# List steps between the tiles of a Chebyshev layer, its first tile's products ahead of the marked rows, and a later wait for a norm's root

### What is the reference?

```python
h = jnp.maximum(_layernorm(x, axis=-1), 0.0)
x = x + _L0_gnn_ref(h, edge_index, ...)      # graph convolution
h = jnp.maximum(_layernorm(x, axis=-1), 0.0)
x = x + _L1_gnn_ref(h, ...)                  # tensor product over edges
h = jnp.maximum(_layernorm(x, axis=-1), 0.0)
x = x + _L2_gnn_ref(h, ...)                  # Chebyshev, below
h = jnp.maximum(_layernorm(x, axis=-1), 0.0)
x = x + _L3_gnn_ref(h, ...)                  # two relational layers

def _cheb_conv(x, src, dst, norm, W0, W1, b):
    def prop(h):
        return jax.ops.segment_sum(h[src] * norm[:, None], dst, num_segments=x.shape[0])
    out = x @ W0
    tx1 = prop(x)
    out = out + tx1 @ W1
    return out + b
...
h = _cheb_conv(x, src, dst, norm, W1_0, W1_1, b1)
h = _layer_norm(h, gamma, beta)
h = jnp.where(h >= 0, h, NEG_SLOPE * h)
out = _cheb_conv(h, src, dst, norm, W2_0, W2_1, b2)
```

### Which lines change?

In the front block, VectorE makes code groups 5 to 8 (before: only group 5) between the moments of the norm and the wait for its root. In the Chebyshev block the list steps leave the splits of both convolutions and are called one part at a time after a tile's row, after rows 1, 2, 3, 4 and 6 of the first convolution and 0 and 1 of the second. GpSimd's copies of the list begin two tiles later with four instead of three per tile. ScalarE rounds the counts of tile t+1 before it waits for VectorE's use of tile t. TensorE computes the first tile's own product and its products with the counts before the products of the marked rows.

```diff
-            FIRST = 5
+            FIRST, AHEAD = 5, 9
...
-            for g in range(FIRST, FIRST + 1):
+            for g in range(FIRST, AHEAD):
                 codes(g)
             dve.wait_ge(rooted, 1)
...
-            for g in range(FIRST + 1, SETS_OF_COLS):
+            for g in range(AHEAD, SETS_OF_COLS):
...
-            per = -(-lists // BINS)
+            per = -(-lists // (BINS - 2))
...
-                if u == BINS:
+                if u == BINS + 2:
                     pool.wait_ge(list_step, LIST_STEPS)
                     pool.wait_ge(v.meta_in, 16)
-                if u >= BINS:
-                    for k in range(t * per, min(lists, (t + 1) * per)):
+                if u >= BINS + 2:
+                    for k in range((t - 2) * per, min(lists, (t - 1) * per)):
                         copy_list(k)
...
                 low_part(0, m)
-                if m == 3:
-                    list_order()
...
+            list_parts = {1: list_bounds, 2: list_passed, 3: list_ranks, 4: list_places, 6: list_codes, BINS: list_sums, BINS + 1: list_words}
...
                 if conv == 1:
-                    dve.wait_ge(few_kept, 2)
-                    list_places()
-                    low_part(1, 0)
-                    low_part(1, 1)
-                    list_codes()
-                    low_part(1, 2)
-                    low_part(1, 3)
-                    list_sums()
-                    low_part(1, 4)
-                    list_words()
-                    for t in range(5, BINS):
+                    for t in range(BINS):
                         low_part(1, t)
...
+                    if u == 4:
+                        dve.wait_ge(few_kept, 2)
+                    if u in list_parts:
+                        list_parts[u]()
...
+            def round_counts(m):
+                if m >= 2:
+                    act.wait_ge(rest_set, m - 1)
+                    act.wait_ge(exact_set, m - 1)
+                act.activation(rounded[:, m % 2, :], by_src[:, m, :], ACT.Copy).then_inc(rounded_set, 1)
+
+            round_counts(0)
             for conv in range(2):
                 for t in range(BINS):
-                    if conv == 0:
-                        act.activation(rounded[:, t % 2, :], by_src[:, t, :], ACT.Copy).then_inc(rounded_set, 1)
                     act.wait_ge(projected, conv * BINS + t + 1)
                     act.activation(high[:, t, :], ps[:, t % 4, :], ACT.Copy, scale=v.dinv_cheb[:, t:t + 1]).then_inc(high_set, 1)
                     if conv == 0:
+                        if t + 1 < BINS:
+                            round_counts(t + 1)
...
                 pe.wait_ge(v.weights_in[2 * conv], 32 if conv == 0 else 16)
+                pe.wait_ge(scaled, base + BINS // 2 + 1)
+                own(conv, 0)
                 if conv == 0:
                     pe.wait_ge(few_total, 1)
                     pe.wait_ge(few_made, 3)
                     pe.matmul(ps[:, 4, 0:1], before_m, marked_total, start=True, stop=True).then_inc(before_ready, 1)
+                pe.wait_ge(scaled, base + BINS)
+                pe.wait_ge(exact_set, BINS)
+                neighbours(0)
+                if conv == 0:
                     pe.wait_ge(picked, 2)
...
-                pe.wait_ge(scaled, base + BINS)
...
-                pe.wait_ge(exact_set, BINS)
                 for t in range(BINS + 1):
...
-                        for k in range(KT):
-                            pe.matmul(ps[:, g, :], hT[:, k, t * P:(t + 1) * P], v.weights[:, 2 * conv, k, :], start=(k == 0), stop=(k == KT - 1))
-                        for m in range(BINS):
-                            pe.matmul(ps[:, g + 1, :], counts[:, m, t * P:(t + 1) * P], high[:, m, :], start=(m == 0), stop=False)
-                            pe.matmul(ps[:, g + 1, :], counts[:, m, t * P:(t + 1) * P], low_rows[m], start=False, stop=False)
+                        if t >= 1:
+                            own(conv, t)
+                            neighbours(t)
```

More of the change, by code:

```diff
@@ L1397, in step, with list_bounds @@
                 dve.wait_ge(list_step, steps[0])
-            def list_order():
+            def list_bounds():
                 dve.wait_ge(list_no_set, 1)
@@ L1406, in list_order, with list_passed @@
                 step(dve.tensor_tensor(low_end, low_end, v.pair_start[:], ALU.add))
+            def list_passed():
                 for out_, bounds in ((low, v.pair_start[:]), (low_seen, low_end)):
@@ L1411, in list_order, with list_ranks @@
                 step(dve.tensor_tensor(low, low, low_seen, ALU.subtract))
+            def list_ranks():
                 step(dve.memset(ones_pairs, 1.0))
@@ L1544, in _, with own, neighbours @@
         def _(pe):
+            def own(conv, t):
+                for k in range(KT):
+                    pe.matmul(ps[:, 2 * (t % 2), :], hT[:, k, t * P:(t + 1) * P], v.weights[:, 2 * conv, k, :], start=(k == 0), stop=(k == KT - 1))
+            def neighbours(t):
+                for m in range(BINS):
+                    pe.matmul(ps[:, 2 * (t % 2) + 1, :], counts[:, m, t * P:(t + 1) * P], high[:, m, :], start=(m == 0), stop=False)
+                    pe.matmul(ps[:, 2 * (t % 2) + 1, :], counts[:, m, t * P:(t + 1) * P], low_rows[m], start=False, stop=False)
             for conv in range(2):
```

### What did one profiled run look like?

One profiled execution on the slowest core, in us unless ns is written; L12 is line 12 of the kernel. 1 busy time (PEld: TensorE's weight loads), 2 busy tenths in 40 slices (PEclk: granted clock), 3 DMA queues, 4 the chain that ended last, 5 costly groups with the idle time before them and its releaser, 6 DMA issues. The chain is left out here.

```text
span 1524.5 us, 19896 instructions
## 1 busy us (share of the span) xinstructions
PE 1406.5 (92%) x5533; PEld 787.4 (52%) x5540; DVE 1037.5 (68%) x2020; ACT 610.4 (40%) x1506; POOL 829.7 (54%) x1004
## 2 busy tenths in 40 slices
PE   5897789979999999998889899899999989999997
PEld 3674225656666666667346456344344444444443
DVE  8767997538888988887555732599833438994344
ACT  2346875346777777774510111453000036310000
POOL 3877760338777777771000024346777715576774
PEclk9999999989999999999989999899999989999999
DMA  7000000035444444447600030238987723797786
GB/s 275 25 26 28 27 26 18 7 100 133 119 126 123 126 125 121 127 117 140 248 0 0 0 139 28 90 137 313 353 279 211 208 64 115 249 343 225 210 264 179
DMA packets 141181, 207.58 MB, mean 136 GB/s; under 512 B 72768, under 2 KB 74304, under 8 KB 141120
## 3 DMA queue, kind: packets, MB, share of 16 engines
q0 software_dynamic: 40352, 123.02, 27.2%
q1 hardware_dynamic: 100448, 83.73, 17.4%
q10 hardware_dynamic: 320, 0.07, 0.0%
HBM read 147.83 MB, written 58.93 MB: 136 GB/s over the span
## 5 line engine op out<-in xcount | busy, mean ns | idle before, releaser
L1754 DVE SCALAR_TENSOR_TENSOR counts_by_dst<-ps,comp,counts_by_dst 128x512 f32<-128x512 f32 x336 | 222.3, 744 | 32.8 <-ACT counts_by_src L1800 31.2
L1841 PE MATMUL ps<-basis,h_cols 128*128 128x512 f32 x512 | 224.0, 601 | 1.5 <-PEq L1297 1.5
L1194 ACT ACTIVATE hot_y<-hot,slot 128x128 f32<-128x128 f32 x600 | 182.6, 388 | 0.1
L1091 POOL DMA_INDIRECT h_cols<-up_table,nodes x150 | 145.4, 970 | 43.5 <-issue 21.6
L1256 PEld LDWEIGHTS ps<-hot_y,msg 128*128 128x128 f32 x1200 | 157.7, 197 | 21.2 <-issue 1.4
L1841 PEld LDWEIGHTS ps<-basis,h_cols 128*128 128x128 f32 x512 | 98.7, 193 | 125.1 <-issue 120.4
L1256 PE MATMUL ps<-hot_y,msg 128*128 128x128 f32 x1200 | 160.2, 277 | 0.0
L1142 DVE TENSOR_TENSOR counts_by_dst<-counts_by_dst,ps 128x1024 f32 x76 | 92.8, 1221 | 45.0 <-PE ps L1258 44.4
L1258 PE MATMUL ps<-hot_y,msg 128*128 128x384 f32 x300 | 122.4, 490 | 0.0
L1709 POOL DMA_INDIRECT counts_by_src<-rel_table,list_rows x96 | 91.1, 949 | 52.7 <-issue 24.7
L1099 POOL TENSOR_TENSOR vector_y<-h_cols,slot 128x768 f32<-128x768 f32 x75 | 110.9, 1479 | 3.1 <-DMA h_cols<-up_table,nodes 1.6
(11 more groups left out here) (345 smaller groups left out, 2685.2 us busy)
## 6 DMA issues: line engine op xcount, KB each, us to landing
rel_table<-counts_by_dst SPq DMA_DIRECT2D x16, 1024.0 KB, 5.9
rel_table<-counts_by_dst SPq DMA_DIRECT2D x8, 1280.0 KB, 6.4
rel_table<-weights SPq DMA_DIRECT2D x4, 2048.0 KB, 14.0
basis<-in_L_gnn_basis SPq DMA_DIRECT2D x8, 1024.0 KB, 11.4
rel_table<-counts_by_dst SPq DMA_DIRECT2D x8, 768.0 KB, 3.5
edge_slots<-zeros SPq DMA_DIRECT2D x10, 512.0 KB, 4.7
hidden<-edge_slots SPq DMA_DIRECT2D x76, 64.0 KB, 2.3
weights<-in_L_gnn_W SPq DMA_DIRECT2D x4, 1024.0 KB, 11.1
```

The lines of the kernel that those rows point to most:

```text
L1091: pool.indirect_dma_start(out=G[:, r, q, :], out_offset=None, in_=v.up_table, in_offset=bass.IndirectOffsetOnAxis(ap=nodes[r][:, q:q + 1], ...
L1194: last = act.activation(hot_y[b][:, q, m, :], hot[r][:, q, :], ACT.Copy, scale=slot[r][:, q, 4 + m:5 + m])
L1754: dve.scalar_tensor_tensor(row, ps[:, 4 * (t % 2) + b, :], comp[:, layer, k:k + 1], row, ALU.mult, ALU.add).then_inc(dve_mix, 1)
L1841: last = pe.matmul(ps[:, 4 * (t % 2) + b, :], hT[:, k, t * P:(t + 1) * P], basis[:, b, k, :], start=(k == 0), stop=(k == KT - 1))
```

### How fast was the old version?

| | before |
|---|---|
| time, median of 3 runs | 1523.07 us |
| the profiled execution's own time | 1526.26 us |
| its span | 1524.5 us |
| granted TensorE clock, mean | 0.972 of full |
| busy: TensorE / VectorE / ScalarE / GpSimd | 92% / 68% / 40% / 54% |
| VectorE splitting the first convolution's tiles | 732.1 to 767.9 us |
| VectorE on the first convolution's rows | 787.0 to 851.2 us |
| VectorE on the second convolution's first row | from 895.0 us |

### Did it help?

Faster: a run takes 0.7% less time than it did.

The change took 1513.85 us (median of four runs, 1512.35 to 1514.84) against 1523.28 us before in the same comparison (1523.06 to 1527.85). The ratio is 0.993 with a 95% interval of 0.991 to 0.9951, so the kernel is 0.5 to 0.9% faster: 9.4 us by the medians, 10.7 by the ratio.

The account below looks back on a forecast made before the run. The prediction took three places of the span to change, each with its own limit, and the rest to shift: 1523.07 - 6 - 8 + 6.3 - 0.7 = 1514.7 us. It predicted 1514.5 us, range 1507.5 to 1521.

Parts of the forecast that it names:

- The front, forecast -6: Front block: with three more code groups made first, TensorE's 6.3 us stall for one-hots goes; -6 us.
- the fear that the stall would come back as a late norm: Front block: the norm's shift comes too late for its rows, so the stall's gain is given back.
- The head of the first convolution, forecast -8: First Chebyshev convolution's head: -6.9 idle time filled, -2 products not starting after a pause, +1 waiting for ScalarE's copies; -8 us.
- The list steps behind the rows, forecast +6.3: First convolution's tiles: moved steps stall TensorE 2.3 us behind tile 4, delay the last tile 3.9 behind tile 6; +6.3 us.
- The second convolution, forecast -0.7: Second convolution: the two remaining list steps fit, and early products fill under 1 us; -0.7 us.
- The layers behind were to shift only: The rest of the span, above all the relational layers: only shifts, with no term in the sum.
- The strongest rival, 1526 us: Front and first convolution: late norm shift gives back the front's gain, long steps cost about +11 against -8; 1526 us.

### Why was the prediction right, and where its terms were off?

The main cause of the outcome, 1513.85 us against 1523.28, is idle time of TensorE that went in two places, less idle time that came in a third. The front's 6.3 us stall went: with that part of the change alone the kernel took 1518.68 us against 1525.19. The 6.88 us of idle time at the head of the first convolution went: with TensorE's order and ScalarE's early rounding alone it took 1515.69 against 1525.19. Against that, the two 6.17 us list steps behind the rows of tiles 4 and 6 made TensorE wait 5.85 us more: with those steps put back it took 1507.58 us, 6.3 below the change. The total was forecast at 1514.5 us, and every place and every direction was as forecast.

That the total came within 0.7 us is in part luck. In the traces every term came out more in favour of the change than forecast: about -6.9, -10, +5.9 and -1.2, together -12 where the forecast had -8.4. The errors do not cancel; what closes the gap is that the timed medians give only 9.4 us. The interval of the ratio, 7.5 to 13.7 us, holds both, and against the fourteen other runs of the kernel before (median 1525.19) the change would be worth 11.3. The same terms fit the parts timed alone: the traces give 6.9 us for the front and 10.3 for the order with the early rounding, the ratios 7.5 and 10.1; for all but the long steps the traces give about 18, the ratio 18.1.

- *The front, forecast -6.* The step was that VectorE need not wait for GpSimd's root so soon, that TensorE's stall behind it goes, and that the norm's rows do not come to wait instead. That held. Alone this part measured -6.5 us by the medians, and the start of the first projection is 6.9 us earlier over three traces each. The shift is ready at 71.1 us and first used at 79.3, so the fear that the stall would come back as a late norm was unfounded.
- *The head of the first convolution, forecast -8.* This term was mis-sized: it measured -10.1 us, and -9.6 in the kernel with the long steps put back, which has the same head. Its three parts were right: -6.9 for the idle time (6.88 went), -2 for small products that do not start after a pause (5.71 to 3.62 us), +1 for a wait for ScalarE's copies (0.77 came). What it left out is the pause of 0.84 us ahead of the sixteen small products, which also went, and the small product of the count, 0.28 us shorter. The 64 projections took 29.71 us and not 30.38, but with the same work they take 29.7 to 30.6 over the six traces, with the old order and the new, so these 0.67 us are not shown to come from the change.
- *What brings the head's gain.* The prediction named both the tile's own product in the idle time and the list steps taken out of the split. The two do not add: the order and the early rounding alone shorten the head by 8.8 us, the moved lists alone by 5.7, both together by 9.6 to 10.1. The moved lists bring only 0.8 to 1.3 us that the rest does not.
- *The list steps behind the rows, forecast +6.3.* Right in its mechanism: transposes stand one tile's products behind the row, so about 2 us of lateness is free, then a step of 6.17 us makes TensorE wait. Forecast 2.3 us at one transpose and 3.9 at the last tile; measured 2.41 and 9.02 - 5.58 = 3.44, together 5.85. With only the lists moved the time did not change (ratio 1.0002): -5.7 at the head and +6.0 in the tiles. VectorE sets this cost: from the first to the last row it takes 64.03 us in both kernels with all steps moved, however fast TensorE's products between them were.
- *The second convolution, forecast -0.7.* Measured -1.2 in the trace of the change (112.57 us from row 0 to row 0 against 107.93 is +4.64, less 5.85), and -1.5 in the two other kernels with the new order. The two list steps behind its first rows, one of 6.16 us, cost nothing: the eight rows take 58.15 us, before 58.18. An idle time of 1.66 us ahead of the four-row products went, and 0.77 us of waiting for ScalarE came.
- *What the sum does not hold.* The layers behind were to shift only. They are 1.1 us shorter from row 0 of the second convolution to the end (628.4 us against 629.5), at the start of the last layer, where TensorE comes out of a 6.62 us pause and its first products take 1.5 us less. The granted clock differs there (last section), and the change touches no work there; whether it belongs to the kernel or to the one execution that was traced is open.

The traces of before and after alone would have given 13.9 us for this change, where the timed runs give 9.4: the profiled execution of before was 3.0 us above its median. A sum of terms should be held against the timed runs, and a trace against more than one other trace.

The strongest rival, 1526 us, wanted two things: the front's gain given back because the norm's shift comes too late, and about 11 us of cost from the two long steps. Neither happened: the shift is ready 8.2 us ahead of its first use, and the steps cost 5.85 us.

### What carries over to other kernels?

A side step that is put behind a row is free while it is shorter than the engine's idle time at that row plus the slack of the row's reader, less the lateness carried in. In the first convolution the idle time is 2.4 us and the slack 2.3 (a row is done at 809.33 us and its transposes start at 811.64 in the kernel before): steps of up to 3.6 us cost nothing, and one of 6.17 with 0.9 carried in comes by this estimate to a wait of 2.4 us, where 2.41 was measured. In the second convolution, with 4.6 us of idle time, a step of 6.16 us cost nothing. Where another engine sets the pace of a stage, as the projections do in the second split, the same long steps cost nothing; move such work to that stage and leave the balanced one alone. When two parts of a change aim at the same wait, run each alone: here 8.8 and 5.7 us made about 10 and not 14.5.

### What did the hardware show that I had not expected?

The scatter of one kernel follows the granted clock of TensorE. The 14 runs of the kernel before that the experiments share have mean granted clocks and times like these:

```
clock  us
0.977  1523.17
0.975  1524.80
0.974  1525.58
0.971  1527.50
0.970  1527.63
0.964  1533.91
```

Thirteen thousandths of clock go with 10.7 us, as much as the whole gain of this change by its ratio. The kernel with the front alone spreads in the same way, from 1516.07 us at 0.978 to 1521.51 at 0.973.

How much of a stretch is run at the low level (1.2 GHz) after a pause also differs between traces of the same work. The front of the whole change and of the kernel with the front alone is the same code. Behind the same pause of 1.22 us, these two show:

```profile
132.72 1.89 PE L710 MATMUL ps<-zero_b 128*128 128x512 bf16 x8 [1.22 <-ACT payload_rest L591]
```
```profile
132.67 3.57 PE L710 MATMUL ps<-zero_b 128*128 128x512 bf16 x8 [1.22 <-ACT payload_rest L591]
```

The granted clock from 90 to 137 us is 1.00 in the first and 0.90 in the second, and the products of the counts start 1.4 us apart, at 134.6 and 136.0 us. So it is at the start of the last layer. TensorE has stood 6.62 us, and its first eight projections take, in the kernel before and in the kernel after,

```profile
1239.04 3.65 PE L1816 MATMUL ps<-ident,h_rows 128*128 128x128 f32 x16 [6.62 <-PEq L1606]
1242.48 4.86 PE L1841 MATMUL ps<-basis,h_cols 128*128 128x512 f32 x8
```
```profile
1226.58 3.36 PE L1831 MATMUL ps<-ident,h_rows 128*128 128x128 f32 x16 [6.62 <-PEq L1621]
1229.77 3.60 PE L1856 MATMUL ps<-basis,h_cols 128*128 128x512 f32 x8
```

The second is at the full 2.4 GHz in its eight projections, 3.60 us, and the first is not yet, 4.86; the four numbers add up to 8.5 us before and 7.0 after. The granted clock over the 15 us around it is 0.66 before and 0.77 after. From the last bias of the layer ahead to the last start of the projections the three kernels with TensorE's new order at the head take 116.7 to 116.8 us, the three with the old one 118.2 to 118.3; why the head, over 400 us earlier, should set this is open. The grouping may also be chance: there is one trace of each kernel, and the three with the old head are of executions 1.6 to 3.0 us above their kernels' medians, the three with the new head from 1.5 below to 0.3 above. The Trainium skill, page "TensorE: Matmul & The Clock Gate", Part 1 ("The HAM clock gate"), says that the same kernel shows different numbers of slow products after a start, from run to run. The front of the whole change and of the kernel with the front alone agrees: the same code and pause were followed by slow products in one trace and by none in the other. No kernel here was traced twice.

The same holds for the sixteen small products of the marked rows: behind an idle time of 6.88 us they took 5.71 us, with no pause ahead of them 3.62. The granted clock between the last projection and row 0 was 0.80 before (761.4 to 787 us) and 1.00 after (753.3 to 769.6). So this idle time of TensorE cost more than its own length, 2.1 us on top of 6.88. Other pauses cost less: after 9.02 us of idle time in the kernel after, the four transposes took 1.08 us where they take 0.66 without a pause, and the 64 projections behind them 29.20, less than the 29.47 of the kernel before after 5.58 us. And one pause of 2.41 us was followed by eight products of 3.60 us in the whole change and of 6.02 us in the kernel with the lists alone moved, where they cost nothing, since TensorE would have waited for VectorE's last row anyway.
